# A four-layer graph network on one core: node layers reordered, offsets loaded sixteen at a time

**Profile.** The page is one execution under the profiler, slowest core; times in us unless marked ns, Lnnn a source line. Parts: engine busy times, 40 slices in busy tenths (PEclk is TensorE's granted clock), DMA queues, the critical chain, the costliest instruction groups (busy, mean ns, idle before and its releaser), DMA issues. The chain is left out here.

```text
span 12061.2 us, 158917 instructions
## 1 busy us (share of the span) xinstructions
PE 6622.2 (55%) x37108; PEld 5080.8 (42%) x37109; DVE 5145.4 (43%) x14154; ACT 3100.5 (26%) x5721; POOL 8290.2 (69%) x8992
## 2 busy tenths in 40 slices
PE   1366666678599999974333333333333354444443
PEld 1244444468555555553333333333333344444442
DVE  6355555555466655652111111211111255555555
ACT  4122222211454444431111111111111132222223
POOL 3677777744177777766777777777777757777773
PEclk6688888899899999986555555655565556666665
DMA  5733333367344444443333334333333355555553
GB/s 186 167 104 104 104 104 104 105 199 247 103 130 134 134 134 133 133 136 99 105 106 107 105 109 122 100 106 105 105 105 109 115 158 168 169 171 169 168 168 82
DMA packets 1141632, 1571.51 MB, mean 130 GB/s; under 512 B 392219, under 2 KB 871105, under 8 KB 1078672
## 3 DMA queue, kind: packets, MB, share of 16 engines
q1 hardware_dynamic: 870128, 994.47, 25.3%
q0 software_dynamic: 271392, 575.74, 17.7%
HBM read 917.86 MB, written 651.63 MB: 130 GB/s over the span
## 5 line engine op out<-in xcount | busy, mean ns | idle before, releaser
L1469 POOL DMA_INDIRECT E_got<-table,E_idx x3136 | 2962.5, 945 | 1022.9 <-issue 955.1
L1546 PE MATMUL ps<-E_got,E_onehot 128*128 128x128 f32 x6272 | 1455.5, 425 | 2460.7 <-DMA E_got<-table,E_idx 2402.5
L1546 PEld LDWEIGHTS ps<-E_got,E_onehot 128*128 128x128 f32 x6272 | 1351.8, 327 | 2564.2 <-issue 2564.2
L2091 POOL DMA_INDIRECT m_got<-table,idx x1568 | 1483.6, 946 | 707.5 <-issue 473.9
L1803 POOL DMA_INDIRECT by_source<-to_send,pos_i x1568 | 1528.1, 975 | 489.7 <-issue 454.5
L2337 POOL DMA_INDIRECT a_got<-table,a_idx x1568 | 1479.7, 944 | 554.6 <-issue 477.5
L1480 DVE COPY E_idx<-src_T 128x8 int32 (+1 forms) x392 | 88.7, 226 | 3146.1 <-PE ps L1546 3145.3
L1575 ACT ACTIVATE E_sums<-ps 128x512 f32<-128x512 f32 x784 | 468.5, 598 | 3486.6 <-PE ps L1546 3486.6
L2456 PE MATMUL ps<-a_msg,a_onehot 128*128 128x136 f32 x3136 | 614.1, 371 | 47.7 <-ACT a_sums L2483 47.7
L2456 PEld LDWEIGHTS ps<-a_msg,a_onehot 128*128 128x128 f32 x3136 | 567.6, 270 | 76.4 <-ACT a_sums L2483 76.4
L1739 PE MATMUL ps<-of_bucket,up_to 128*128 128x400 bf16 x392 | 162.5, 415 | 770.7 <-DVE of_bucket L1691 685.5
(11 more groups left out here) (455 smaller groups left out, 13636.3 us busy)
## 6 DMA issues: line engine op xcount, KB each, us to landing
runs<-E_sums SPq DMA_DIRECT2D x196, 1024.0 KB
g_rows<-by_source SPq DMA_DIRECT2D x124, 1056.0 KB
runs<-a_sums SPq DMA_DIRECT2D x98, 1088.0 KB
ranks_in<-ranks_d SPq DMA_DIRECT2D x99, 1024.0 KB
rows_in<-by_run SPq DMA_DIRECT2D x1568, 64.0 KB
runs<-m_sums SPq DMA_DIRECT2D x98, 1024.0 KB
E_got<-table,E_idx POOLq DMA_INDIRECT x3136
ea<-edge_attr SPq DMA_DIRECT2D x97, 512.0 KB
```

The costliest lines, as they stand in the source:

```text
L1469: nc.gpsimd.indirect_dma_start(got[:, v, t, :], None, tab_in, bass.IndirectOffsetOnAxis(ap=idx4[:, v, t:t + 1], axis=0)).then_inc(gathered ...
L1546: ins = nc.tensor.matmul(bank(2 * (v % 2) + t // 4)[:, (t % 4) * F:(t % 4 + 1) * F], onehot[:, v, t, :], got[:, v, t, :], start=True, stop ...
L2091: nc.gpsimd.indirect_dma_start(got[:, v, t, :], None, tab_in, bass.IndirectOffsetOnAxis(ap=idx4[:, v, t:t + 1], axis=0)).then_inc(gathered ...
```

**Old kernel.**

| what | us |
|---|---|
| median of 3 runs (lowest to highest) | 12072.92 (12066.64 to 12073.34) |
| profiled execution: its time / its span | 12062.9 / 12061.2 |
| source sums, 2516 to 3073: TensorE / VectorE / ScalarE / GpSimd busy | 472.44 / 284.46 / 74.92 / 217.03 |
| first layer, 3073 to 3272: the same | 128.90 / 95.59 / 134.88 / 0.00 |
| second layer and what follows, 5316 to 5500: the same | 109.48 / 96.12 / 69.67 / 102.52 |
| last layer, 11875 to 12061: the same | 71.38 / 100.64 / 91.50 / 96.94 |
| a gather on GpSimd in a node layer / idle before the next | 0.94 / 0.30 |

**Reference program.**

```python
x = _layernorm(x + L0(x))   # out = gelu(bn([x, mean of messages]) @ W2 + b2)
x = _layernorm(x + L1(x))   # out = sum of (relu(combined @ Wn1 + bn1) @ Wn2 + bn2) + x
x = _layernorm(x + L2(x))   # two normalised graph convolutions, relu
x = _layernorm(x + L3(x))   # attention: alpha = ex / (denom + 1e-10); sums @ Wout + bout
```

**Modification.** In L0 the two transposes and the product of an update become separate steps: `turn_x` of window k+2 and the product of k+1 are issued before the table product of k, and the second transpose of k+2 after it. ScalarE activates window k+1 before it copies window k's turned values, and updates k+2 afterwards; VectorE adds the product of k+1 right after the norm of k (L0 and L1). In L3 the maximum, the subtraction and the exponential move two windows ahead (`tops`, `powers`), with a ring of 4 in place of 3. In `source_sums` GpSimd loads sixteen offsets at the head of each lap of four units, in place of four ahead of each unit.

```diff
-        RING = 3
+        RING = 4 if kind == "L3" else 3
...
+                if kind in ("L0", "L1"):
+                    for k in range(2):
+                        if kind == "L0":
+                            turn_x(k)
+                        if k:
+                            product(0)
+                        turn_agg(k)
+                    for k in range(NWIN):
+                        if kind == "L0" and k + 2 < NWIN:
+                            turn_x(k + 2)
+                        if k + 1 < NWIN:
+                            product(k + 1)
+                        table(k)
+                        if k + 2 < NWIN:
+                            turn_agg(k + 2)
+                    return
...
+                def powers(k):
+                    f = fac[:, k % RING, :, H:2 * H]
+                    act.wait_ge(c["exponent"].sem, c["exponent"].at(k + 1))
+                    nc.scalar.activation(f, f, ACT.Exp).then_inc(c["exponent_out"].sem, 1)
...
+                if kind == "L3":
+                    for k in range(2):
+                        powers(k)
                 if has_product:
                     update(0)
+                if kind == "L0":
+                    activate(0)
+                if kind in ("L0", "L1"):
+                    update(1)
                 if kind == "L2b":
                     activate(0)
                 for k in range(NWIN):
-                    if kind == "L0":
-                        activate(k)
-                    if has_product and k + 1 < NWIN:
+                    if kind == "L3" and k + 1 < NWIN:
                         update(k + 1)
+                    if kind == "L3" and k + 2 < NWIN:
+                        powers(k + 2)
...
+                    if kind == "L0" and k + 1 < NWIN:
+                        activate(k + 1)
                     if has_table:
-                        act.wait_ge(c["normed_turned"].sem, c["normed_turned"].at(k + 1))
-                        nc.scalar.activation(turned[:, 2, :, :], pN, ACT.Copy).then_inc(c["normed_turned_out"].sem, 1)
+                        keep_turned(k)
+                    if kind in ("L0", "L1") and k + 2 < NWIN:
+                        update(k + 2)
...
+                def tops(k):
+
+                    top, f = (fac[:, k % RING, :, q * H:(q + 1) * H] for q in range(2))
+                    got_m = agg_of(k)[:, :, F + H:F + 2 * H]
+                    if k >= RING:
+                        dve.wait_ge(c["normed"].sem, c["normed"].at(k - RING + 1))
+                    dve.wait_ge(nodes_in[k].sem, nodes_in[k].at(16 * moves(x_in, k)))
+                    nc.vector.tensor_tensor(res_of(k), x_of(k), rows(m["bout_rows"]), ALU.add).then_inc(c["batch_done"].sem, 1)
+                    dve.wait_ge(rows_in_sem[k].sem, rows_in_sem[k].at(16 * WB))
+                    nc.vector.tensor_scalar(top, got_m, MAX_FLOOR, None, ALU.max).then_inc(top_chain.sem, 1)
+                    dve.wait_ge(top_chain.sem, top_chain.at(k + 1))
+                    nc.vector.tensor_tensor(f, got_m, top, ALU.subtract).then_inc(c["exponent"].sem, 1)
...
+                if kind == "L3":
+                    for k in range(2):
+                        tops(k)
                 update(0)
                 update(1)
+                if kind in ("L0", "L1"):
+                    add_product(0)
                 for k in range(NWIN):
-                    if has_product:
+                    if kind == "L3" and k + 2 < NWIN:
+                        tops(k + 2)
+                    if kind == "L3":
                         add_product(k)
                     norm(k)
+                    if kind in ("L0", "L1") and k + 1 < NWIN:
+                        add_product(k + 1)
                     if k + 2 < NWIN:
                         update(k + 2)
...
-                def add(n, parity):
-                    _, at = nc.values_load_multi_w_load_instructions(
-                        sum_at[0:1, bass.ds(n * GU, GU)], engines=(mybir.EngineType.Pool,), min_val=0,
-                        max_val=(BUCKETS - 1) * SUM_W)
+                def add(n, parity, at):
...
                 with pool.Fori(0, LAPS) as i:
+                    _, places = nc.values_load_multi_w_load_instructions(
+                        sum_at[0:1, bass.ds(i * GU * RINGS, GU * RINGS)], engines=(mybir.EngineType.Pool,), min_val=0,
+                        max_val=(BUCKETS - 1) * SUM_W)
                     for v in range(RINGS):
-                        add(RINGS * i + v, v % 2)
+                        add(RINGS * i + v, v % 2, places[GU * v:GU * (v + 1)])
```

More of the change, by code:

```diff
@@ L1045, in node_layer @@
         update_chain, norm_chain = stage_chains
-        per_update = {"L0": 1, "L1": 1, "L2b": 3, "L3": 5}[kind]
+        top_chain = c["x_turned"]
+        per_update = {"L0": 1, "L1": 1, "L2b": 3, "L3": 4}[kind]
         per_norm = {"L0": 3, "L1": 2, "L2b": 3, "L3": 2}[kind]
@@ L1120, in _, with turn_x @@
             def _(pe):
-                def update(k):
-                    if kind == "L0":
+                def turn_x(k):
                         pe.wait_ge(nodes_in[k].sem, nodes_in[k].at(16 * moves(x_in, k)))
@@ L1129, in update, with turn_agg @@
                         ins.then_inc(c["x_turned"].sem, 1)
+                def turn_agg(k):
+                    if kind == "L0":
                         pe.wait_ge(c["x_turned_out"].sem, c["x_turned_out"].at(k + 1))
@@ L1139, in update, with product @@
                     ins.then_inc(c["agg_turned"].sem, 1)
+                def product(k):
                     pe.wait_ge(c["agg_turned_out"].sem, c["agg_turned_out"].at(k + 1))
@@ L1150, in update @@
                     ins.then_inc(c["product"].sem, 1)
+                def update(k):
+                    turn_agg(k)
+                    product(k)
                 def table(k):
@@ L1193, in _, with keep_turned @@
             def _(act):
+                def powers(k):
+                    f = fac[:, k % RING, :, H:2 * H]
+                    act.wait_ge(c["exponent"].sem, c["exponent"].at(k + 1))
+                    nc.scalar.activation(f, f, ACT.Exp).then_inc(c["exponent_out"].sem, 1)
+                def keep_turned(k):
+                    act.wait_ge(c["normed_turned"].sem, c["normed_turned"].at(k + 1))
+                    nc.scalar.activation(turned[:, 2, :, :], pN, ACT.Copy).then_inc(c["normed_turned_out"].sem, 1)
                 def update(k):
[L1195 to L1198, removed]
                     if kind == "L0":
@@ L1271, in update @@
                     now, xk = res_of(k), x_of(k)
-                    if k >= RING and kind != "L2b":
+                    if k >= RING and kind not in ("L2b", "L3"):
                         dve.wait_ge(c["normed"].sem, c["normed"].at(k - RING + 1))
@@ L1297, in update @@
                         top, f, den = (fac[:, k % RING, :, q * H:(q + 1) * H] for q in range(3))
[L1298 to L1302, removed]
+                        got_d = agg_of(k)[:, :, F:F + H]
                         dve.wait_ge(c["exponent_out"].sem, c["exponent_out"].at(k + 1))
@@ L1406, in node_layer @@
         ran += {"L0": ["x_turned", "x_turned_out", "agg_scaled", "activated", "exponent"], "L1": ["batch_done"],
-                "L2b": ["activated", "agg_scaled"], "L3": ["batch_done", "exponent", "exponent_out", "agg_scaled"]}[kind]
+                "L2b": ["activated", "agg_scaled"], "L3": ["batch_done", "exponent", "exponent_out", "agg_scaled", "x_turned"]}[kind]
         ran += ["agg_turned", "agg_turned_out", "product"] * has_product + ["product_out"]
```

**Effect.** New time over old: 0.9952, so close to no change.

The kernel after took 12014.47 us (four runs, 12014.20 to 12015.19), the kernel before beside it 12073.13 us: 58.7 us less, a ratio of 0.9952 (95% interval 0.9938 to 0.9966). The gain is real, and two thirds of the 88 us forecast.

What follows compares the result with a forecast made beforehand. GpSimd was taken to pace the source sums, and waits among ScalarE, VectorE and TensorE the first and last layers. Savings of 45, 31, 12 and 0 us, together about 88, gave 11985 us, range 11950 to 12025.

Steps and rivals of the forecast that it cites:

- the 88 us forecast: Whole kernel: about 45 us from source sums, 31 from last layer, 12 from first layer, 0 from second layer.
- the last layer, 31 us forecast: Last layer: the exponential leaves the ring, a group falls from 11.81 to about 9.2 us; 2.6 us on twelve groups.
- the sum: The prediction's adding up of gains over source sums and layers, together about 88 us.
- The two table loads: Last layer, ScalarE: counted with the exponential as 2.8 us of the 9.2 us a group.
- the source sums, 45 us forecast: Source sums: sixteen offsets at once drop three of four standstills, saving 0.36 us on 124 units, all on the path.
- TensorE's bound of 4.0 us a unit: Source sums: after the change TensorE bounds, 3.81 us and a short gap, about 4.0 us a unit.
- the first layer, 12 us forecast: First layer: two ScalarE waits go, the second transpose stands behind the table product; about 0.9 us on thirteen groups left.
- the second layer, 0 us: Second layer: TensorE and ScalarE keep their order, only a VectorE addition moves ahead of an update, so 0.
- The delay of 2.2 us a group on VectorE: Second layer, part of the other side: VectorE's update delays the statistics by 2.2 us on thirteen groups.
- The other side: Costly sixteen-offset load in source sums plus second-layer delay: about 12100 us; chance of slower by over 0.2% was 0.02.
- The rival: Source sums: sixteen offsets cost four times four, emptying two copies each lap; with second-layer delay about 12100 us; no separate chance.

**Why the forecast of 88 us was right in its direction and 30 us too large.**

**What made the kernel faster.** The main cause is the last layer. Before the change its exponential stood on ScalarE behind the normalisation of an earlier group, and VectorE, which needs it to scale the sums, waited 35.9 us for it over fourteen groups. With the maximum, the subtraction and the exponential two groups ahead that wait is gone, and the layer went from 185.1 to 152.0 us. With the last layer's change alone the kernel was 32 us faster (ratio 0.9973, 0.9963 to 0.9983). The second cause is the load of sixteen offsets, alone worth 18 us (0.9986, 0.9976 to 0.9995) and 21.8 us in the traces of the whole change. The new order of the first two layers alone changed nothing (1.0005, 0.9995 to 1.0014).

**Right in size: the last layer, 31 us forecast, 33.1 us in the traces.** That the exponential leaves the chain is shown. What sets the pace then came out otherwise: the sum let the chain of ScalarE, VectorE and TensorE set it, at 9.2 us a group, above the 8.7 us that seven gathers would need. In the trace after, the chain that ended last runs through the gathers, whose 98 issues span the same 126 us as before; with 97.2 us busy and 29.6 us between them they make 9.1 us a group, so by that chain the layer is now bound by GpSimd, though no run made the gathers faster. That 9.2 and 9.1 lie so close is luck. The two table loads were counted rightly, at 1.28 us each.

**Wrong: the source sums, 45 us forecast, 21.8 us in the traces.** The step that failed was that TensorE bounds once three of four standstills are gone. It took one load of sixteen to stand about as long as one load of four. It does not: four offsets stood 1.77 us, sixteen stood 5.63 us, 3.2 times as long. A lap kept 5.63 of its 7.48 us, part of what it saved came back as waits of adds for the adds before them (36.2 us in the stage), and GpSimd went on setting the pace at about 4.2 us a unit. Most of the 5.63 us is not the load but the two range checks that go with each offset. Without them the sixteen offsets stood 1.91 us, first to last add fell from 518.3 to 441.6 us, and the kernel's ratio was 0.9893 in place of 0.9952. So the checks cost 3.72 us a lap, 0.12 us each on average. Four loads of four have the same number of checks, so the change can have saved only what comes once with each load. The Trainium skill, on its page "Runtime: NRT & Kernel Launch", section "Instruction fetch mechanics", puts a register load (`TENSOR_LOAD`) at about 200 ns a register, even in bulk. By that figure an estimate for twelve more offsets is 2.4 us; here, where the offsets lie in SBUF, all sixteen took 1.91 us with the lap's branch, so the measurement is lower.

**Wrong in the same term: TensorE's bound of 4.0 us a unit.** It was read from a unit of 32 matmuls that took 3.81 us after a wait, with a gap added. With the offsets loaded once ahead of the loop TensorE ran without a gap, 127 matmuls in 14.35 us, 3.6 us a unit; a stretch that begins after a wait has about 0.2 us on top (3.81 less 3.6, an estimate). The two errors have opposite signs: with a standstill of 1.91 us, near what was assumed, the source sums gave close to 100 us (540.1 to 441.6), not 45.

**Wrong: the first layer, 12 us forecast, none measured.** The layer's normalisations span 171.5 to 171.9 us in four kernels with the new order and 170.4 to 173.5 us in three without. The forecast let two waits of ScalarE go, 1.07 and 2.07 us, put the second transpose behind the table product, and still left 0.9 us a group as gain. Two steps failed. The 2.07 us were read from one group; in the eleven others that wait was 0.42 us. And the sum left TensorE's clock out. The two waits did go, but a new one stands behind the table product and the transposes. In the two groups at a granted clock of 1.00 (2.4 GHz) the product took 1.83 us, the new wait was 1.70 us, and a group took 11.80 us in place of 12.90, a gain of 1.10 us and near the forecast. In nine others, at 0.75 to 0.87 over the group, the product took 2.09 to 3.36 us, the wait was 2.69 to 3.34 us, and a group took 13.31 to 13.54 us: what the order gained there, the lower clock took back. With the second transpose, and ScalarE's copy ahead of it, moved before the table product, that wait was 0.27 us in most groups, a group at a clock of 1.00 took 10.37 us, and the normalisations took 145.3 us. So the order at the table product held the gain back, together with the clock that was granted there; why the clock was lower in some groups than in others the runs do not show.

**Right: the second layer, 0 us.** TensorE and ScalarE keep their order there. The delay of 2.2 us a group on VectorE that the forecast named as its risk does not show: the layer's normalisations span 135.8 to 138.2 us in the five kernels with the new order, and 134.8 to 138.2 us in the three without.

**The other side.** The rival said that sixteen offsets may cost as much as four times four, in one standstill that empties the two copies, for 12100 us. It was nearer the truth on the cost (5.63 of 7.48 us) than the sum was. But the copies did not run empty: after the first lap GpSimd never waited for ScalarE, so the 1.85 us a lap that were saved still counted, less the waits between adds.

**What to carry to other kernels.**

Before counting the standstill ahead of an indexed loop as a fixed cost, look at what the engine runs in it: if it is checks that come with each value, fetching more values at once saves little; here the checks were 3.72 of 5.63 us. A stage's next limit is to be read from a stretch in which that engine runs without gaps, not from one piece between two waits. A wait that is to be saved is to be read from all groups, with the granted clock of each: one group can be the exception. When work is moved ahead on one engine, write down what it now stands behind on the engine that feeds it; a wait that has only moved shows as about the same sum of idle time on other lines.

**What the runs showed of the hardware.**

- A range check of a loaded offset on GpSimd cost 0.12 us on average, an estimate: leaving out 32 of them took 3.72 us off a standstill (5.63 us to 1.91 us).
- An add on GpSimd that waits for the add before it began 0.25 us after that add's end within a unit of four, and 0.41 us after it at the head of a unit.
- The product of the table in the first layer, 14 matmuls, took 1.83 us where the granted clock was 1.00 (2.4 GHz), and 3.36 us where it was 0.50 (1.2 GHz; 3129.42 to 3132.57 in the kernel after). TensorE had waited 2.08 us just before the slow one, and 2.08 to 2.21 us before products of 1.83 us, so this wait alone does not decide the level.
- ScalarE's function changes in the last layer cost 1.28 us each: the load (11928.65 to 11929.93) began 0.02 us after the instruction before it had ended, and the exponential 0.01 us after the load's end (11929.94). The Trainium skill, page "ScalarE: Activation LUTs", section "What ACT_TABLE_LOAD costs", adds a drain of about 1380 ns to a load of about 1283 ns: the load agrees, and no such drain stood on either side of it here.
